# Choosing the PSUM bank by longest use ago, and a fourth bank for three more heads

### What does this kernel compute?

```python
# layer 1, attention: 16 query heads, 4 key/value heads, head width 128, causal
qkv = x @ w_qkv.T
qg, k, v = split(qkv); q, gate = split(qg)
q = rope(layernorm(q, q_norm_w, q_norm_b), cos, sin)
k = rope(layernorm(k, k_norm_w, k_norm_b), cos, sin)
scores = einsum('bhqd,bhkd->bhqk', q, k) / sqrt(128)
attn = softmax(where(causal, scores, -inf))
out = einsum('bhqk,bhkd->bhqd', attn, v) * sigmoid(gate)
x = x + ga * (out @ w_o.T)
# layer 1, feed-forward
h = silu(h @ w_gate) * (h @ w_up)          # 256 -> 1024
h = keep_2_largest_of_4(h)
x = x + gb * (h @ w_down)
```

### Which lines change?

A product beside the heads takes, among the slots allowed at its step, the one claimed longest ago by such a product, where before a running count chose it. And X1 is among the allowed slots up to step 58, where before it was up to step 55.

```diff
-WIDE = range(-1, 3 * HQ + 8)
+WIDE = range(-1, 3 * HQ + 11)
 ALL_SLOTS = ("M0", "M1", "M2", "O0", "S0", "S1")
 
 
 def layer1_jobs(steps):
     jobs = []
-    turns = 0
+    used_at = {}
     for n, works in steps:
...
             if n is not None and n >= NHEADS + min(LAST_WO) - HQ:
                 slots = ("M2",) if work[0] == "wo" else ("M0", "M1") if n < NHEADS else ("M0", "M1", "S0", "S1")
-            jobs.append((work[:2] if work[0] in ("wo", "down") else work, slots[turns % len(slots)]))
-            turns += 1
+            slot = min(slots, key=lambda s: used_at.get(s, -1))
+            used_at[slot] = len(jobs)
+            jobs.append((work[:2] if work[0] in ("wo", "down") else work, slot))
```

### Where does the old version spend its time?

The page is one execution under the profiler, slowest core; times in us unless marked ns, Lnnn a source line. Parts: engine busy times, 40 slices in busy tenths (PEclk is TensorE's granted clock), DMA queues, the critical chain, the costliest instruction groups (busy, mean ns, idle before and its releaser), DMA issues.

```text
span 752.6 us, 14824 instructions
## 1 busy us (share of the span) xinstructions
PE 662.1 (88%) x5082; PEld 472.5 (63%) x5082; DVE 566.4 (75%) x1221; ACT 448.4 (60%) x1214; POOL 308.6 (41%) x395
## 2 busy tenths in 40 slices
PE   5999998998777768889989799989999999999977
PEld 4546666688334546557656567757766776687654
DVE  4687776737456885789889778878987997997635
ACT  2765552333236666775774866766877687767611
POOL 2005775600486445447437426435542642320000
PEclk9989999699998989999999989999999999999999
DMA  9202800744215444444446544646575565656610
GB/s 322 80 1 83 308 1 17 257 140 143 74 42 107 127 128 102 101 75 79 94 95 84 105 78 99 120 92 126 100 141 119 99 145 120 147 130 140 133 25 15
DMA packets 220459, 82.67 MB, mean 110 GB/s; under 512 B 197377, under 2 KB 214629, under 8 KB 220384
## 3 DMA queue, kind: packets, MB, share of 16 engines
q1 hardware_dynamic: 218464, 78.62, 45.6%
q0 software_dynamic: 768, 2.06, 0.9%
q10 hardware_dynamic: 1152, 1.05, 0.4%
HBM read 29.30 MB, written 4.19 MB: 45 GB/s over the span
## 4 chain that ended last, share of the span: by engine, by line
PE 43%; DVE 17%; issue 11%; DMA 10%; ACT 9%; POOL 7%; SPq 3%; ACTq 0%; DVEq 0%; POOLq 0%
PE psum L682 41%; DMA arena<-arena 6%; DVE arena L1666 2%; ACT arena L1219 2%; DVE arena L1724 2%; DVE arena L1675 1%; SPq L648 1%; DMA arena<-dtb 1%; POOL arena L1965 1%; ACT arena L1230 1%; DVE arena L1734 1%; DVE arena L1683 1%; DMA x<-in_x 1%; SPq L637 1%; ACT arena L1280 1%
## 5 line engine op out<-in xcount | busy, mean ns | idle before, releaser
L682 PE MATMUL psum<-arena 128*128 128x128 f16 (+6 forms) x4598 | 613.4, 292 | 67.4 <-ACT arena L1219 20.6
L682 PEld LDWEIGHTS psum<-arena 128*128 128x128 f16 (+2 forms) x4598 | 417.8, 122 | 233.1 <-issue 72.9
L1230 ACT ACTIVATE arena<-arena 128x128 f16<-128x128 f32 (+7 forms) x128 | 99.5, 777 | 112.9 <-DVE arena L1671 85.8
L1675 DVE SCALAR_TENSOR_TENSOR arena<-arena 128x128 f16<-128x128 f32 (+7 forms) x128 | 115.2, 900 | 39.6 <-ACT arena L1230 38.3
L1666 DVE TENSOR_REDUCE arena<-psum 128x1 f32<-128x128 f32 (+7 forms) x128 | 94.9, 742 | 17.5 <-PE psum L682 17.3
L1219 ACT ACTIVATE arena<-psum,arena 128x128 f32<-128x128 f32 (+7 forms) x128 | 94.2, 736 | 12.5 <-DVE arena L1666 12.3
L1837 POOL TENSOR_SCALAR ln_t<-ln_mv 128x1 f32<-128x1 f32 (+1 forms) x28 | 7.7, 274 | 95.6 <-DVE ln_mv L1357 94.4
L1280 ACT ACTIVATE arena<-psum 128x128 f32<-128x128 f32 x160 | 41.6, 275 | 5.1 <-PE psum L682 5.1
L1970 POOL TENSOR_TENSOR dtb<-arena,route 128x512 f16<-128x512 f32 x21 | 24.8, 1179 | 48.1 <-ACT route L1288 48.1
L1965 POOL TENSOR_TENSOR arena<-arena 128x512 f32<-128x512 f32 x24 | 38.4, 1600 | 10.2 <-DVE arena L1724 9.7
L1839 POOL TENSOR_TENSOR arena<-arena,half_neg 128x4 f32<-128x4 f32 x40 | 41.1, 1029 | 3.3
(11 more groups left out here) (195 smaller groups left out, 816.6 us busy)
## 6 DMA issues: line engine op xcount, KB each, us to landing
arena<-in_W SPq DMA_DIRECT2D x16, 352.0 KB, 7.9
arena<-in_wqkv SPq DMA_DIRECT2D x20, 256.0 KB, 2.9
arena<-arena SPq DMA_TRANSPOSE x134, 3.2
arena<-in_W SPq DMA_DIRECT2D x8, 256.0 KB, 4.9
arena<-in_wo SPq DMA_DIRECT2D x8, 256.0 KB, 3.1
arena<-in_wmod SPq DMA_DIRECT2D x3, 512.0 KB, 5.9
arena<-in_W_in SPq DMA_DIRECT2D x1, 1156.0 KB, 9.7
x<-in_x SPq DMA_DIRECT2D x2, 512.0 KB, 5.6
```

Of the source, the lines that this page charges most:

```text
L682: return nc.tensor.matmul(out, lhsT=lhsT, rhs=rhs, start=start, stop=stop)
L1230: ac(ph[:, n % 2, 0:keys(n)], pr[:, n % 2, 0:keys(n)], ACT.Copy, scale=rinv[:, n % 4:n % 4 + 1]).then_inc(p_hi, 1)
L1675: stt(ph[:, n % 2, keys(n):2 * keys(n)], pr[:, n % 2, 0:keys(n)], rinv[:, n % 4:n % 4 + 1], ph[:, n % 2, 0:keys(n)], ALU.mult, ALU.subtrac ...
```

### How long did it take before?

| | before |
|---|---|
| time, median of 3 runs | 750.96 us (749.64 to 755.05) |
| the profiled execution's own time | 754.39 us |
| its span in the trace | 752.6 us |
| granted clock of TensorE, mean | 0.959 |
| TensorE busy | 662.1 us (88%) |
| VectorE busy | 566.4 us (75%) |
| ScalarE busy | 448.4 us (60%) |
| GpSimd busy | 308.6 us (41%) |
| first and last row maximum of the heads (L1666) | 229.0 and 707.2 us |

### Faster or slower?

Run time stayed within half a per cent, down by 0.48%.

The changed kernel takes 748.66 us (median of 20 runs, 744.81 to 755.43), the kernel before 753.11 us in the same comparison. The ratio is 0.9952, with a 95% interval of 0.993 to 0.9975: about 0.5%, 3.6 us, faster (1.9 to 5.3 us).

A forecast was written before the change was run, and what follows sets the result against it. VectorE's own work was taken to limit the gain: 3.5 us passing on, and a little more for the clock, gave 750.96 - 4 = 747 us, with 744 to 751 us in 8 of 10 cases.

The forecast's parts named there:

- the rule matters only at the edges: Beside the heads: both rules reuse a bank after three or four claims, so choice matters only where the bank set changes.
- The bank wait of 3.27 us: Head 57: TensorE idles 3.27 us until VectorE's rotation has read the projection's bank; the fourth bank avoids this.
- The fourth bank was last read by the sum into x: Head 57: that sum began at 422.52, so the second gate and up product can start at 428.26 us.
- VectorE and ScalarE idle 1.58 and 3.12 us for the scores of head 62: Behind head 57's wait: scores come at 436.61, and VectorE and ScalarE idle 1.58 and 3.12 us for them.
- The scores behind the wait come some 5 us earlier: Behind head 57's product: scores done near 431 after the change, where before they came at 436.61, some 5 us earlier.
- Only the smaller part, VectorE's 3 to 3.6 us, passes on: Heads 56 to 58: TensorE gains 3.27 plus up to 3 us, VectorE 3 to 3.6; 3.5 us passes on.
- a little more for the clock: Small unsized addition for TensorE's granted clock, 0.68 over 10 us there, beside the 3.5 us within the 4 us total.
- Part can be given back at the next waits on rotations: After head 57: some gain may be lost at the next waits on rotations or on transposes by DMA; no size given.
- its slower case: Heads shift against the transposes; a later head loses several us with a clock drop, twice over: 759 us.

### Why was the prediction right, and the step in it that was mis-sized?

The main cause is one wait of TensorE for a bank. Before, with three banks in head 57, the second gate and up product was the third claim after the projection and fell on its bank, and TensorE idled for 3.27 us until VectorE had finished the projection's rotation. Moving that one product to the free fourth bank, with all else left as before, gave a ratio of 0.9951 (0.9921 to 0.9981). The whole change gave 0.9952 (0.993 to 0.9975). Keeping the whole change but putting that product back on the projection's bank gave 1.0022 (0.9999 to 1.0044).

Point by point:

- *The two rules give the same distances once the set of banks is constant, so the rule matters only at the edges.* It held. The rule with the old, shorter stretch of four banks gave 1.0015 (0.9983 to 1.0048). The longer stretch with the old running count gave 0.9962 (0.9933 to 0.9991).
- *The bank wait of 3.27 us is what goes.* It held. In the changed kernel the 24 gate matmuls and the 21 behind them run as 45 without a gap, in 4.12 us. What was not foretold is a small new wait of 0.59 us, because the third gate and up product now takes the projection's bank.
- *The fourth bank was last read by the sum into x.* A slip. It is released by the scaled product one instruction ahead (L1797, at 422.07 us). The product could start at 428.26 us either way.
- *VectorE and ScalarE idle 1.58 and 3.12 us for the scores of head 62.* A slip for ScalarE: its wait of 3.12 us ended at 435.41 us, ahead of those scores (done at 436.92 us). VectorE had released it late, because it had itself idled 2.24 us for the late product.
- *The scores behind the wait come some 5 us earlier.* It held, with a little more. Counted from the row maximum of head 61, the scores of head 62 are done after 7.40 us before (436.92 less 429.52) and after 1.42 us in the changed kernel (432.82 less 431.40), 5.98 us earlier.
- *Only the smaller part, VectorE's 3 to 3.6 us, passes on, and a little more for the clock.* This is the term that was mis-sized. That VectorE limits what passes on is right: head 62's row maximum gained 3.44 us and not TensorE's 5.98 us, and from head 61 to 64 VectorE was busy for 9.31 of the 9.60 us. But the forecast took VectorE's room at that one row maximum. It idled again behind it, 1.83 us ahead of the row maximum of head 63, and that went too: head 63 gained 5.37 us, and the stretch took 9.60 us in place of 14.87. On TensorE's side, 3.27 us are the wait and 2.7 us are matmuls that ran at the lower clock (from the start of the product at 431.53 to the end of the mask matmul, the last of the scores, at 436.92 it was 5.39 us before; the same work took 2.67 us after, from 430.15, which is 428.65 plus the 1.50 us of the gate columns, to 432.82). The 2.7 us belong to this one trace. With the new rule but the old, shorter stretch of four banks, and with the whole change but the product put back on the projection's bank, the wait was the same and that work took 4.25 and 4.49 us, so the lower clock cost 1.6 and 1.8 us. In both, heads 61 to 64 took 13.64 us, 4.04 us more than in the changed kernel.
- *Part can be given back at the next waits on rotations.* It came so, and cost 1.65 us at the first place of the same kind, head 73. The path is the one that the forecast named for its slower case, a drop of the clock at a later head, but once and not for several us. The three kernels without the wait in head 57 needed 6.99 to 7.01 us between the row maxima of heads 77 and 78, the three with it 5.34 or 5.35. The wait there is nearly the same in all (2.59 to 2.79 us in those three, 2.56 us in the others), but the 27 matmuls behind it took 4.70 to 4.77 us in the three kernels without the wait, where the granted clock of the stretch was 0.83. In the other three they took 3.11 us, at 1.00.

So between the two traces compared, a gain under-sized by 1.3 us (4 forecast, 5.27 measured) and a loss of 1.65 us that had been named but not put into the sum nearly cancelled. Against the two other traces with the wait the gain was 4.04 us, as forecast, and the loss would leave 2.4 us. Between these the times cannot decide: 3.6 us measured, with 1.9 to 5.3 us in the interval. The forecast of 4 us off owes part of its accuracy to luck. Its 747 us was counted from 750.96 us, the median of three runs; the kernel before took 753.11 us in the comparison and the changed one 748.66 us.

On the clock, the rows show two levels: the matmuls of 512 columns follow each other at about 0.43 us behind the wait and at about 0.22 us elsewhere, about 1.2 and 2.4 columns a nanosecond, which are the levels of 1.2 and 2.4 GHz. The Trainium skill, page "TensorE: Matmul & The Clock Gate", section "What's actually happening", says that how busy TensorE has recently been sets how many clock pulses the gate lets through. The trace agrees as far as it goes: half speed follows the 3.26 or 3.27 us of idleness in head 57 in all three kernels that have it, and never occurs between heads 61 and 64 in the three without that wait.

The same page of the Trainium skill, in that section, calls the number of slow matmuls variable from run to run, because the gate's window runs free of the program. What the traces here show of that is that the same wait in head 57 cost 1.6, 1.8 and 2.7 us of slower matmuls in three kernels, and that of six waits of 2.56 to 2.79 us at head 73, three were followed by half speed and three were not.

What stays open is why those three were exactly the kernels that had no wait in head 57. Six traces, one for each kernel, show that it goes together with it and not through which link, and no run tested it. With one trace of each it can be chance. Nor can the times show the 1.65 us by themselves: the intervals are 1.7 to 2.5 us to either side. The mean granted clock of whole executions does not show a net gain either: it is 0.956 over 35 executions of the kernel before and 0.957 over 20 of the changed one, and within the kernel before alone it goes from 0.945 to 0.964.

### What carries over to other kernels?

Where banks rotate, look not at how many there are but at whose bank each product gets, and how long that reader still holds it when the claim comes. One product moved from a bank with a slow reader (square, then two passes of VectorE) to a free one gave 3.7 us (1.4 to 6.0), and the new rule for all other claims gave nothing that can be measured. Where the number of banks changes in the middle of a loop, read the claims around that step one by one. Count a removed wait of TensorE together with the slow matmuls behind it (3.27 us and 1.6 to 2.7 us here). Then ask over several heads, not at one, how much idle time the next engine has to give: in the kernel before, VectorE had 5.65 us over three heads, and its 9.2 to 9.3 us of work stayed. And a later wait of the same kind may take some of it back, as it did in all three kernels without the wait here.

### What did the runs show of the hardware that was not expected?

A wait of TensorE of 2.6 us had no after-effect in three kernels and cost 1.6 to 1.7 us of slower matmuls in three others, with the same instructions around it. One of 3.27 us was followed by half speed each time, but for 1.6 us more in one kernel and 2.7 us in another. And two traces of nearly equal kernels differ by up to 2.5 us in heads 0 to 61, where the edit is of no account. So the trace of a change worth 0.5% has to be read in the stretch where it acts: the kernel with the shortest span of all, 747.0 us, was one of the two that were not faster.
